# Edge rows of a two-pass graph kernel: one 1 MB load for a group in place of four of 256 KB

### What does this kernel compute?

```python
# layer 0
msg = relu(x[src] + edge_attr)                      # first pass over the edges
agg = segment_sum(msg, dst)
h = 2 * x + agg
f = bn1(h); f = gelu(f @ W1.T + b1) @ W2.T + b2
x = layernorm(x + bn2(h + f))
# layer 1
m = gelu((x[src] + edge_attr) @ W1m + b1m) @ W2m + b2m   # second pass
agg = segment_sum(m, dst) / max(degree, 1)
u = gelu(agg @ W1u + b1u) @ W2u + b2u
x = layernorm(x + layer_norm(x + u) * gamma + beta)
```

### Which lines change?

The edge rows of the four pairs of a group are loaded into four neighbouring slots by one transfer of 8 KB per partition. It is issued when the fourth pair of the group two before (whose slots they are) has been copied, and signals one semaphore, on which all four copies wait. The slots' other three semaphores count only the second pass.

```diff
+LOADED = 4
...
-        e_sb = [e_all[:, s, :].rearrange("p (t d) -> p t d", d=D) for s in range(ERING)]
...
         def edge_rows(n):
             g, j = divmod(n, PAIRS)
             rows = edge[first_edge(g):first_edge(g) + GROUP, :].rearrange("(p u) d -> p u d", u=TILES)
-            return rows[:, 2 * j:2 * j + 2, :]
+            return rows[:, 2 * j:2 * (j + LOADED), :]
+
+        def e_slots(n):
+
+            return e_all[:, n % ERING:n % ERING + LOADED, :].rearrange("p s (t d) -> p (s t) d", d=D)
+
+        def e_loaded(s):
+
+            return e_in[s % ERING // LOADED * LOADED]
...
         def e_used_again(i, s):
             each = 32 if s % PAIRS == 2 else 16
-            return each * (2 * i) + each * (s // ERING + 1) + 16 * (M // ERING)
+            return each * (2 * i) + each * (s // ERING + 1) + (0 if s % LOADED else 16 * (M // ERING))
...
             for n in range(ERING):
-                sp.dma_start(e_sb[n], edge_rows(n)).then_inc(e_in[n], 16)
+                if n % LOADED == 0:
+                    sp.dma_start(e_slots(n), edge_rows(n)).then_inc(e_in[n], 16)
...
-                if n + ERING < M:
+                head = n + 1 - LOADED
+                if n % LOADED == LOADED - 1 and n + ERING < M:
                     sp.wait_ge(e_moved, n + 1)
-                    sp.dma_start(e_sb[n % ERING], edge_rows(n + ERING)).then_inc(e_in[n % ERING], 16)
+                    sp.dma_start(e_slots(head), edge_rows(head + ERING)).then_inc(e_in[head % ERING], 16)
...
             def move_edges(i, s):
-                act.wait_ge(e_in[s % ERING], e_used(i, s))
+                act.wait_ge(e_loaded(s), e_used(i, s))
```

### What does the profiler show before the change?

The page is one execution under the profiler, slowest core; times in us unless marked ns, Lnnn a source line. Parts: engine busy times, 40 slices in busy tenths (PEclk is TensorE's granted clock), DMA queues, the critical chain, the costliest instruction groups (busy, mean ns, idle before and its releaser), DMA issues.

```text
span 2146.1 us, 38365 instructions
## 1 busy us (share of the span) xinstructions
PE 1852.8 (86%) x9090; PEld 1517.4 (71%) x9090; DVE 1513.8 (71%) x3743; ACT 1285.6 (60%) x2640; POOL 1593.8 (74%) x1695
## 2 busy tenths in 40 slices
PE   4998888888888888888878899899889999989997
PEld 3876666666666667666767777777777777777775
DVE  5676666666666666666666877777877877877886
ACT  5766566566566566665455665665665665665664
POOL 7777777777777777777577777777777777777774
PEclk9999999999999999999999999999999999999998
DMA  8999999999999999999687777777777777777773
GB/s 258 327 344 317 310 313 307 314 304 320 309 307 316 311 308 315 318 301 320 216 269 239 220 232 217 236 229 229 224 228 222 233 228 226 227 230 227 224 233 99
DMA packets 349114, 569.44 MB, mean 265 GB/s; under 512 B 48329, under 2 KB 214213, under 8 KB 349045
## 3 DMA queue, kind: packets, MB, share of 16 engines
q1 hardware_dynamic: 268858, 349.78, 50.9%
q0 software_dynamic: 79824, 218.08, 32.4%
q10 hardware_dynamic: 362, 0.85, 0.1%
HBM read 500.59 MB, written 67.94 MB: 265 GB/s over the span
## 4 chain that ended last, share of the span: by engine, by line
POOL 43%; issue 17%; DMA 16%; PE 15%; DVE 6%; ACT 2%; DVEq 1%; ACTq 0%; POOLq 0%
POOL m_all L682 43%; DMA m_all<-in_x,src_p 9%; DMA m_all<-y_scratch,src_u 5%; PE bank L1141 5%; PE bank L1174 3%; PE bank L1215 1%; DVE m_all L1537 1%; PE bank L1049 1%; ACT m_all L858 1%; DVE bank L1560 1%; PE bank L1112 1%; DMA ez<-in_edgeT 1%; DVEq L1493 1%; DMA win_i<-in_dst 1%; PE bank L1257 1%
## 5 line engine op out<-in xcount | busy, mean ns | idle before, releaser
L682 POOL DMA_INDIRECT m_all<-y_scratch,src_u x831 | 790.0, 951 | 256.0 <-issue 239.8
L682 POOL DMA_INDIRECT m_all<-in_x,src_p x816 | 777.3, 953 | 248.6 <-issue 234.6
L1141 PE MATMUL bank<-m_all,sel 128*128 128x257 f32 x1632 | 444.1, 395 | 143.8 <-ACT m_all L858 142.4
L1215 PE MATMUL bank<-w1m_sb,e_all 128*128 128x256 f32 x2040 | 512.6, 392 | 2.5 <-DVE m_all L1680 2.5
L858 ACT ACTIVATE m_all<-m_all 128x512 f32<-128x512 f32 x415 | 261.1, 629 | 383.2 <-DVE m_all L1537 382.0
L1141 PEld LDWEIGHTS bank<-m_all,sel 128*128 128x128 f32 x1632 | 292.4, 191 | 246.5 <-issue 128.7
L1537 DVE TENSOR_TENSOR m_all<-bank,m_all 128x512 f32<-128x512 f32 x415 | 285.3, 689 | 245.7 <-DMA m_all<-in_x,src_p 224.5
L910 ACT ACTIVATE m_hi<-bank 128x512 fp32r<-128x512 f32 x412 | 245.7, 596 | 300.2 <-DVE bank L1560 298.3
L1560 DVE TENSOR_TENSOR bank<-bank,m_all 128x512 f32<-128x512 f32 x415 | 288.6, 695 | 189.7 <-DMA m_all<-y_scratch,src_u 121.4
L1215 PEld LDWEIGHTS bank<-w1m_sb,e_all 128*128 128x128 f32 x2040 | 381.5, 198 | 46.4 <-DVE m_all L1680 2.9
L1257 PE MATMUL bank<-m_lo,sel 128*128 128x256 f32 x824 | 264.5, 345 | 90.1 <-DVE sel L1457 80.0
(11 more groups left out here) (200 smaller groups left out, 1974.6 us busy)
## 6 DMA issues: line engine op xcount, KB each, us to landing
e_all<-in_edge SPq DMA_DIRECT2D x416, 256.0 KB, 5.3
e_all<-in_edgeT SPq DMA_DIRECT2D x204, 256.0 KB, 3.6
ez<-in_edgeT SPq DMA_DIRECT2D x103, 384.0 KB, 4.8
z_scratch<-zc SPq DMA_DIRECT2D x103, 384.0 KB, 5.9
e_all<-z_scratch SPq DMA_DIRECT2D x103, 256.0 KB, 4.9
m_all<-y_scratch,src_u POOLq DMA_INDIRECT x831, 3.8
e_all<-z_scratch SPq DMA_DIRECT2D x103, 128.0 KB
m_all<-in_x,src_p POOLq DMA_INDIRECT x816, 5.3
```

The source lines that it names most:

```text
L682: pool.indirect_dma_start(out=m_sb[n % ROUND][:, t, :], out_offset=None, in_=table, in_offset=bass.IndirectOffsetOnAxis(ap=sources(g, u), ...
L1141: return pe.matmul(psum[:, 0:D + 1], selection[:, u, :].bitcast(F32), m_all[:, slot, u % 2, 0:D + 1], start=(u == 0), stop=(u == TILES - 1 ...
L1215: last = pe.matmul(z_bank(s)[:, t * D:(t + 1) * D], eT_sb[s % ERING][:, k, t * P:(t + 1) * P], w1m_sb[:, k, :], start=(k == 0), stop=(k == ...
```

### How fast was the old version?

| | before |
|---|---|
| time of the profiled execution | 2147.9 us |
| its span | 2146.1 us |
| TensorE matmul busy | 1852.8 us (86%) |
| GpSimd busy | 1593.8 us (74%) |
| VectorE busy | 1513.8 us (71%) |
| ScalarE busy | 1285.6 us (60%) |
| DMA packets | 349,114; 569.44 MB; 265 GB/s over the span |
| granted TensorE clock | 0.976 of full |

### What was expected?

The prediction took GpSimd's unbroken gather issue to bound the first pass, so fewer edge-load issues gain nothing. It added 1 us for the ends: 2147.9 + 1 = 2149 us, range 2143 to 2157 us.

### Did it help?

About level: a run takes 0.19% more time than it did.

The changed kernel takes 2151.34 us (median of 26 runs, 2147.65 to 2157.23) against 2146.81 us (27 runs, 2144.34 to 2151.33) of the kernel before. The ratio is 1.0019, with a 95% interval of 1.0013 to 1.0025: it is slower by 0.19%, some 4 us (2.8 to 5.4 us), within the 0.3% that was forecast as the likeliest case.

A forecast was written before the change was run, and what follows sets the result against it.

The forecast's parts named there:

- the likeliest case: Whole kernel: time within 0.3% of before, chance 0.75, against 0.09 for faster and 0.16 for slower.
- a gather costs 1.26 us whatever the edge loads do: First pass, GpSimd: 0.95 us issue plus 0.3 us before the next, so 10 us per group of four pairs; no gain.
- the refills would not be late enough to matter: Edge ring, first pass: a 1 MB refill takes 7.8 to 12.8 us, wanted in 12.5 us; at worst just late.
- The lower bound: Edge ring refill: 256 KB landing in 5.3 us, with 768 KB more at 309 GB/s, makes 7.8 us.
- later gathers would not reach GpSimd: First pass: the gather ring is 40 us deep, under 10 used; vector waits of 224.5 us may grow without reaching GpSimd.
- The route to 2173 us: First pass: bursts starve gathers, pace 1.26 to 1.29 us, 25 us over 816 gathers; slower by over 0.3% had chance 0.16.
- The term for the ends: Ends of the pass: later first rows and queued lists' inputs, put at 0 to 3 us, with 1 us added.
- The first rows: Head of the kernel: the first edge rows come about 2.5 us later, at a DMA share of 0.91.
- The lists' inputs queuing behind bigger bursts: Ends of the pass: index lists' inputs may queue behind bigger bursts; part of the 0 to 3 us, no separate size.
- the prediction's 0.95 us for one gather: First pass, GpSimd: one gather issue takes 0.95 us, the larger part of the 1.26 us pace.

### Why was the prediction right, and which terms were mis-sized?

**The main cause.** The kernel became 0.19% slower, about 4 us, and the larger part of that, 2.8 us in the trace, arises in the first 30 us. The first 2 MB of edge rows, handed over as two transfers of 8 KB packets by 3.7 us, hold back a 0.4 KB load of 103 single words on another queue: it is used at 23.3 in place of 19.9 us. From it VectorE makes the gathers' index lists, so GpSimd waits 3.0 us before its 17th gather, which starts at 28.9 in place of 26.1 us. GpSimd sets the pace of the first pass and doesn't make that up: its last gather there starts at 1054.3 in place of 1050.8 us. With only those first two transfers changed and all others as before, the same 3.0 us wait appears and the kernel is slower by a ratio of 1.0013 (1.0004 to 1.0022). With only the first loads put back to 256 KB the wait is gone and 1.0008 (0.9999 to 1.0017) is left. With the small load issued ahead of the others of its queue and every edge load at 1 MB, the loss is gone (0.9999, 0.9990 to 1.0008); the 17th gather then starts 2.4 us earlier than before the change, which hides the smaller second term below.

**That a gather costs 1.26 us whatever the edge loads do** was right. GpSimd's issue took 953 ns on average from 100 to 1050 us against 952 ns, and about 0.3 us went before each. The 312 issues taken off the sync queue gained nothing, and nor did the larger packets: the DMA share stayed 0.93 and the rate 313 GB/s over that stretch.

**That the refills would not be late enough to matter** was right. The bound was 7.8 to 12.8 us for 1 MB where 12.5 us are free. The changed kernel's trace gives no landing time. With 1 MB loads in the kernel whose head was put back it is 6.5 us in the median (longest 9.1), and in the one with the small load first 7.4 us (longest 10.4): medians below even the lower bound, and the longest inside the 12.5 us. The lower bound had charged 768 KB at the whole rate on top of a full 256 KB landing; why the medians lie under it no run shows.

**That later gathers would not reach GpSimd** held too: VectorE's waits for them rose from 224.5 to 251.1 us, the longest from 3.0 to 4.6 us, and GpSimd's issues kept their pace. The route to 2173 us, gathers slowing to 1.29 us, did not open; their pace went from 1.2573 (1024.7 / 815) to 1.2582 us (1025.4 / 815) in the changed kernel, and to 1.2612 us (1027.9 / 815) at most, with the head put back.

**The term for the ends was mis-sized.** It was put at 0 to 3 us, and 1 us was added. It named two things. The first rows did not matter: ScalarE copies the first of them only after it has cleared `acc`, at 29.4 us, having waited for its own held issue (8.0 in place of 4.9 us) and not for them. The lists' inputs queuing behind bigger bursts was the right one. It cost 2.8 us at GpSimd, near the top of the range and not the 1 us that was added, because the lists had hardly any slack: before, they were finished at 25.3 us and the 17th gather was due at 26.1 us. A look at the head's timeline would have shown that; a window of 25 us with a DMA share of 0.91 did not.

**Left out was a small loss in the steady state.** In four traces with 1 MB loads after the head, the gathers from the 17th to the last took 1025.4, 1026.2, 1026.9 and 1027.9 us; in the two with 256 KB loads, 1024.7 and 1024.9 us. The mean difference is 1.8 us, from one trace of each kernel, and in the changed kernel's own trace it is only 0.7 us. The timed runs agree with it: less what each kernel's 17th gather was late or early, the four are 1.3, 1.5, 2.3 and 2.2 us slower than before (an estimate from ratios and traces), and the one with 256 KB loads after the head 0.1 us. The clearest single run is the one with 1 MB loads in packets of 2 KB, where only 0.3 us were lost at the head and the kernel was still 2.6 us slower (0.6 to 4.5 us). It is no wait: GpSimd's idle time before its 816 gathers was 248.6 us before and 248.6 to 248.8 us wherever the head did not wait, while their own busy time grew from 777.3 us to between 778.0 and 780.5 us, with the median of one unchanged at 946 to 947 ns. So the prediction's 0.95 us for one gather, taken as fixed, was short by up to 4 ns in the mean. Why some gathers take longer beside 1 MB loads stays open, and so does whether TensorE's lower clock, which came in the same four kernels, has any part in it.

**How near the number came is in part luck.** The forecast of 2149 us was 2.3 us under the measured 2151.34 us. It stood on a time before of 2147.87 us from three runs, where 27 runs gave 2146.81 us. Against that the change cost about 4 us, of which the forecast had 1 us.

### What carries over to other kernels?

Before merging transfers, ask whether anybody waits for their issue or for the DMA time; here nobody did, and bytes per second did not change. Before making the first loads of a kernel larger, look for the small loads on the path of the engine that sets the pace, above all one that is gathered word by word: here two early transfers of 1 MB on the sync engine's queue delayed such a load of 0.4 KB on ScalarE's queue by 3.4 us. Where such a load exists, try issuing it first: with it ahead of the other loads of its queue, the kernel with 1 MB loads took 2147.23 us, as much as the kernel before.

### What had not been expected of the hardware

- TensorE's granted clock in the steady first pass fell from 1.00 to 0.93 to 0.98 once the edge rows came once a group, in 8 KB and in 2 KB packets alike, and stayed 0.99 to 1.00 between 200 and 1000 us when only the head had large loads. The levels are 1.2 and 2.4 GHz, so a mean of 0.95 is a tenth of the time at the lower one. TensorE's longest wait for a ReLU between 100 and 1050 us was 3.1 and 2.6 us in the two kernels with 256 KB loads after the head, and 3.8 to 4.4 us in the four with 1 MB loads. The Trainium skill, TensorE: Matmul & The Clock Gate, section HAM oscillation, tells of a kernel whose waits for DMA throw the clock back again and again; the traces agree that longer waits and a lower mean go together. What the clock costs here is not shown apart: GpSimd's waits for TensorE stayed at 0.3 us, but the four kernels with the lower clock are also the four with the small loss behind the head.
- The issue of a transfer of a few bytes held ScalarE's queue for 4.9 us before and 8.0 us after, and with it the clearing of `acc` that follows.
- Putting 0.4 KB in front of 384 KB on ScalarE's queue brought 8 KB on the sync queue, issued at 0.72 us in either case, in time for a first gather at 2.9 in place of 5.2 us.
